# Graph layers with max and sum: the last scan's data goes through PSUM by a ScalarE copy

**Trace summary.** The page is one execution under the profiler, slowest core; times in us unless marked ns, Lnnn a source line. Parts: engine busy times, 40 slices in busy tenths (PEclk is TensorE's granted clock), DMA queues, the critical chain, the costliest instruction groups (busy, mean ns, idle before and its releaser), DMA issues.

```text
span 3735.5 us, 45186 instructions
## 1 busy us (share of the span) xinstructions
PE 1853.9 (50%) x7096; PEld 980.7 (26%) x7096; DVE 2240.7 (60%) x4346; ACT 863.5 (23%) x1716; POOL 2810.4 (75%) x2465
## 2 busy tenths in 40 slices
PE   4980006777767777688888633333333333330000
PEld 1220002222233333332332433333333333330000
DVE  5990007777757777677778744444444444442996
ACT  0003305555533333211111111111111111111432
POOL 5777767777757777677777588888888888887775
PEclk9995558888878888866666555555555555555555
DMA  4619926666668877767777433333333333325995
GB/s 170 217 60 350 318 60 178 190 180 179 188 162 207 212 200 212 183 202 212 206 210 214 101 58 57 58 58 57 54 54 56 56 55 55 53 32 173 367 373 201
DMA packets 547303, 581.75 MB, mean 156 GB/s; under 512 B 332692, under 2 KB 351039, under 8 KB 547246
## 3 DMA queue, kind: packets, MB, share of 16 engines
q1 hardware_dynamic: 215530, 247.18, 22.0%
q10 hardware_dynamic: 212548, 260.06, 20.6%
q0 software_dynamic: 119168, 73.96, 14.1%
HBM read 336.87 MB, written 235.06 MB: 153 GB/s over the span
## 4 chain that ended last, share of the span: by engine, by line
POOL 52%; issue 23%; PE 8%; DMA 7%; DVE 7%; POOLq 1%; ACT 1%; SPq 1%; ACTq 0%; DVEq 0%
POOL work L499 27%; POOL agg L542 17%; POOL y_d L547 8%; PE psum L986 2%; PE psum L985 2%; PE psum L974 2%; DMA work<-table,first_g 2%; DMA work<-xpos,src_g 1%; DVE psum L1356 1%; DVE psum L1341 1%; PE psum L947 1%; DMA xl<-agg 1%; DMA work<-table,last_g 1%; POOLq L187 1%; DMA work<-in_x_dram 1%
## 5 line engine op out<-in xcount | busy, mean ns | idle before, releaser
L542 POOL DMA_INDIRECT agg<-work x392 | 667.0, 1702 | 119.9 <-issue 119.9
L1209 DVE TENSOR_TENSOR_SCAN work<-work,psum 64x512 f32<-64x512 f32 x485 | 606.4, 1266 | 166.9 <-PE psum L986 124.9
L947 PE MATMUL psum<-ident,work 64*128 64x64 f32 x1960 | 243.8, 265 | 781.2 <-DVE work L1209 778.1
L547 POOL DMA_INDIRECT y_d<-work,dst_s x392 | 411.9, 1051 | 149.8 <-issue 118.2
L499 POOL DMA_INDIRECT work<-in_x_dram,dst_g x392 | 382.9, 977 | 143.1 <-issue 118.9
L499 POOL DMA_INDIRECT work<-table,last_g x392 | 374.1, 954 | 139.5 <-issue 116.1
L499 POOL DMA_INDIRECT work<-xpos,src_g x392 | 374.1, 954 | 133.6 <-issue 109.7
L499 POOL DMA_INDIRECT work<-table,first_g x392 | 374.2, 955 | 133.3 <-issue 115.0
L947 PEld LDWEIGHTS psum<-ident,work 64*128 64x128 f32 x1960 | 184.1, 166 | 1101.3 <-issue 1101.3
L1313 DVE TENSOR_TENSOR work<-src_f,work 128x4 int32<-128x4 f32 x98 | 17.5, 179 | 540.3 <-DMA agg<-work 539.2
L985 PE MATMUL psum<-work,ident 128*128 128x512 f32 (+1 forms) x392 | 283.9, 815 | 29.4 <-DVE work L1209 28.7
(11 more groups left out here) (144 smaller groups left out, 3423.2 us busy)
## 6 DMA issues: line engine op xcount, KB each, us to landing
work<-same_d SPq DMA_DIRECT2D x392, 128.0 KB, 3.1
xl<-agg SPq DMA_DIRECT2D x96, 520.0 KB, 8.0
work<-in_x_dram ACTq DMA_DIRECT2D x72, 512.0 KB, 5.3
agg<-fill ACTq DMA_DIRECT2D x49, 520.0 KB
agg<-fill ACTq DMA_DIRECT2D x98, 260.0 KB
xpos<-work ACTq DMA_DIRECT2D x48, 528.0 KB, 5.0
part_d<-work ACTq DMA_DIRECT2D x98, 256.0 KB
table<-work ACTq DMA_DIRECT2D x196, 128.0 KB
```

The costliest lines, as they stand in the source:

```text
L542: gp.indirect_dma_start(agg_d[j % 2][:, :], bass.IndirectOffsetOnAxis(ap=add_i[m % 4][:, j:j + 1], axis=0), ga[m % 4][:, j * G:(j + 1) * G ...
L547: gp.indirect_dma_start(y1_d[:, :], index(dst_s, 3, n, j), yy[u][:, j * F:(j + 1) * F], None, bounds_check=N - 1, oob_is_err=False).then_i ...
L947: last = nc.tensor.transpose(bank[:, j * F:(j + 1) * F], rows_t[0:F, j * P:(j + 1) * P], ident[0:F, 0:F])
L1209: v.tensor_tensor_scan(back(out_[0:F, :], l), back(flags[0:F, :], l), back(data[0:F, :], l), start, ALU.add, ALU.max).then_inc(done, 1)
```

**Old kernel.**

| what | value |
|---|---|
| median of 3 runs | 3729.68 us |
| the profiled execution: its time, its span | 3737.34 us, 3735.5 us |
| POOL busy | 2810.4 us, 75% of the span, 2465 instructions |
| DVE busy | 2240.7 us, 60% |
| PE busy | 1853.9 us, 50% |
| ACT busy | 863.5 us, 23% |
| chain that ended last, by engine | POOL 52%, issue 23%, PE 8%, DMA 7%, DVE 7% |
| chain that ended last, top lines | L499 27%, L542 17%, L547 8% |

**Computes.**

```python
def _edge_conv(x, src, dst, W, b, n_nodes):
    xi = x[dst]
    xj = x[src]
    feat = jnp.concatenate([xi, xj - xi], axis=-1)
    msg = jax.nn.relu(feat @ W + b)
    agg = jax.ops.segment_max(msg, dst, num_segments=n_nodes)
    return jnp.where(jnp.isfinite(agg), agg, 0.0)
...
for W, b in ((W0, b0), (W1, b1), (W2, b2)):
    out = _edge_conv(x, src, dst, W, b, n)
    x = jnp.concatenate([x, out], axis=-1)
x = x.reshape(n, GROWTH, N_BLOCKS + 1)
return jnp.max(x, axis=-1)
...
msgs = edge_attr[:, None] * x[col]
agg = jax.ops.segment_sum(msgs, row, num_segments=x.shape[0])
out = agg @ weight + bias
norm = jnp.linalg.norm(out, axis=-1, keepdims=True)
out = out / jnp.maximum(norm, EPS)
...
x = _layernorm(x + _L0_gnn_ref(...), axis=-1)
x = _layernorm(x + _L1_gnn_ref(...), axis=-1)
```

**Change tried.** In the scatter stage a new ScalarE function, `fill3`, copies the loaded output of layer 2 from SBUF into PSUM bank 7, and the scan reads that bank in place of the SBUF buffer. The bank is filled again once the scan of the chunk before has ended. The by-edge transposes, which alternated between banks 6 and 7, now all use bank 6, and each waits for the maximum of the chunk before in place of the one two before.

```diff
+        p_b3, p_s3 = psum[:, 6, :], psum[:, 7, :]
...
+            def fill3(n, k, u):
+                act.wait_ge(q3["d_in"][u], 48 * k + 48)
+                freed(act, q3["scan"], n, depth=1)
+                act.nop(nofuse=True)
+                act.activation(p_s3[0:F, :], pl[u][0:F, :], ACT.Copy).then_inc(q3["fill"], 1)
...
-            stepped(act, [(project3, 2), (sum3, 4), (square3, 1), (root3, 1)], NCH, 4)
+            stepped(act, [(fill3, 0), (project3, 2), (sum3, 4), (square3, 1), (root3, 1)], NCH, 4)
...
             def by_edge3(n, k, u):
                 w = u % 2
                 pe.wait_ge(q3["scan"], n + 1)
-                freed(pe, q3["gmax"], n)
+                freed(pe, q3["gmax"], n, depth=1)
                 pe.nop(nofuse=True)
-                by_edge(p_b[w], fs[w], q3["gb_ready"])
+                by_edge(p_b3, fs[w], q3["gb_ready"])
...
             def scan3(n, k, u):
                 w = u % 2
                 ve.wait_ge(q3["d_in"][u], 48 * k + 48)
+                ve.wait_ge(q3["fill"], n + 1)
                 freed(ve, q3["gb_ready"], n)
-                scan(3, fs[w], fs[1 - w], pl[u], sn[u], n, q3["scan"])
+                scan(3, fs[w], fs[1 - w], p_s3, sn[u], n, q3["scan"])
...
-                add_max(3, n, gm3[w], byf(p_b[w][:, 0:TPC * F]), 48, q3["gmax"], q3["sub"])
+                add_max(3, n, gm3[w], byf(p_b3[:, 0:TPC * F]), 48, q3["gmax"], q3["sub"])
```

More of the change, by code:

```diff
@@ L360, in build @@
         q12[1].update(sems("q1", "fb_ready ts_ready", "", ""))
-        q3 = sems("q3", "scan gb_ready gmax sub sq var std y_ready yt_ready yts z_ready zs eq eqc "
+        q3 = sems("q3", "fill scan gb_ready gmax sub sq var std y_ready yt_ready yts z_ready zs eq eqc "
                   "add_i sum_ready ga_ready", "d_add", "d_in d_y")
```

**Estimate beforehand.** The prediction took GpSimd's queue to bound the scatter stage: 0.53 us saved in each of 98 chunks, 52 us, less about 1 us for the first copy, took 3729.7 us to about 3678 us, range 3662 to 3694.

**After the run.** Faster: a run takes 1.3% less time than it did.

The median is 3679.74 us (3676.79 to 3685.17, 4 runs) against 3729.2 us for the kernel before in the same sitting: a ratio of 0.9866, 95% interval 0.9849 to 0.9883, or 49.5 us less. The profiled execution has a span of 3678.1 us, where it was 3735.5 us.

A forecast was written before the change was run, and what follows sets the result against it.

The forecast's parts named there:

- GpSimd's queue bounds the stage: Scatter stage, 2100 to 3350 us: GpSimd's scattering transfers wait only for their own issue, 0.3 us each; DVE, ACT, PE have slack.
- the 2.10 us transfer: Accumulating transfer starting 0.56 us into each chunk's last scan: 2.10 us against 1.57 us normally, read as held by the SBUF scan.
- weak point: In layer 2's stage, a 0.95 us gather, not an accumulating transfer, was the evidence that a PSUM scan does not hold GpSimd.
- off the path: Scatter stage: the ScalarE copy of 64x512, about 0.59 us, its tie to scan and single bank would not lengthen the time.
- the slower case that the prediction feared: ScalarE stands at the copy until loads land, exposing 0.59 us per chunk: about 3788 us; chance of slower 0.04.
- The sum: Scatter stage: 0.53 us for each of 98 chunks, 52 us, less about 1 us for the first copy, giving about 3678 us.
- The count: Scatter stage: one held accumulating transfer in each of 98 chunks.
- The price: Gain per chunk in the scatter stage: 2.10 - 1.57 = 0.53 us on the accumulating transfer that starts inside the last scan.
- The term of about 1 us for the first copy: Start of the scatter stage: nothing hides the first ScalarE copy, which costs about 1 us.

**Why the prediction was right, and where its sum was made up differently.**

The main cause of the measured 49.5 us: before, the last scan read both operands from SBUF, and in most chunks one accumulating transfer of GpSimd, whose queue sets the length of the scatter stage, started inside that scan and was held until it ended. With one operand in PSUM it is not held. 86 such transfers were held 0.58 us each before (50 us); after, 88 of them 0.01 us each. GpSimd's time in accumulating transfers fell by 48.7 us, and the stage shortened by 50.9 us.

- The prediction said that GpSimd's queue bounds the stage, with nothing but 0.3 us of issue between transfers. It does so before and after; between 2100 and 3300 us its only new wait on VectorE is 1.0 us in all.
- It read the 2.10 us transfer as held by a scan with both operands in SBUF, and named as its weak point that its case without a hold, inside a scan that reads PSUM, was a gather and not an accumulating transfer. The reading held: with the whole change kept but the scan reading SBUF again, the kernel took as long as before (ratio 1.0006, 0.9996 to 1.0017) and the transfer 2.14 us; with the flags in PSUM in place of the data it was as fast as with the change (3679.03 us).
- It said that the copy, its waits and the single bank lie off the path. That held but for the first copy. ScalarE does stand at the copy until the chunk's loads land, 485 us over the stage, as in the slower case that the prediction feared; but from the 13th chunk on the copy ends about 5 us before its scan, and no wait of GpSimd in the stage is put down to ScalarE. With the copy, its waits and the single bank kept and the scan reading SBUF, the time did not change.
- The sum, 0.53 us for each of 98 chunks less 1 us, came to 51 us (3729.7 - 51 is 3678.7, which it gave as about 3678). Its terms were off in ways that nearly cancel, so that its closeness to the measured 49.5 us is in part luck. The count was too large: 86 accumulating transfers were caught in a scan and not 98, since near the start of the stage the scan caught scatters instead, 6 of them. The price, taken from one row, was too small: the 86 were held 0.58 us each on average, so that 50 us were to be had, and 48.7 us came. The term of about 1 us for the first copy was near: it was 0.69 us from that copy's start to the start of the scan that now waits for it.
- A term was left out: with the accumulating transfer ending earlier, the scatters behind it start at another point of VectorE's work. Before, 87 of them were held 0.18 us by VectorE's comparison of sources (16 us); after, 55 were held 0.10 us by the scaling of the rows and 23 were held 0.39 us by the product with the mask (5.5 + 9 = 14.5 us). All scatters together gained 2.7 us. That balance could have gone the other way: in the kernel before with only its scan put later, 16 scatters that started early in that product, which takes 0.69 us and has two SBUF inputs, were held 0.49 us each.

That it matters where a transfer starts, and not only where the operands lie, is shown by this last kernel. It has no copy; the scan, with both operands in SBUF, was only put behind the sum of squares. It took 3684.73 us against 3735.5 us, and its accumulating transfers took 1.58 us on average.

The Trainium skill, SBUF — State Buffer, "Who interferes with whom", says that a VectorE instruction with two SBUF inputs contends with a GpSimd instruction that reads SBUF. The traces agree for the scan (a hold of 0.58 us), the comparison (0.18 us) and the product (0.39 us). The transfers take their row numbers from an index column in SBUF; that it is this reading which is held is inferred, as no run here tells it from the rest of the transfer's issue. The same page of the Trainium skill, "SBUF: two separate sides", has whichever of the two starts first get the shared pair of ports for its whole instruction, while the other is blocked. For VectorE's instruction the traces agree: a caught accumulating transfer ended 1.39 us after the scan. For GpSimd's they do not: a scan that started 0.43 us behind a transfer of 1.58 us took its ordinary 1.27 us, and of 52 products that a transfer met in their first 0.04 us, in the kernel with the scan put later, 49 took 0.72 to 0.77 us instead of 0.69, so at most 0.08 us more. The measurement decides: as far as these rows go, only an early part of a transfer and VectorE's instruction shut each other out.

**What to carry to other kernels.**

Where GpSimd's issuing of indirect transfers sets the time, look in the timeline for transfers of one kind with two durations, and see which VectorE instruction the long ones start in; if it reads two operands from SBUF, put one of them into PSUM, or move the instruction so that no transfer starts in it. Moving needs no copy, but depends on the rhythm of the two queues, which shifts with the gain itself: some 60 scatters were still held here. With one operand in PSUM no accumulating transfer was held wherever it started, here 0.12 to 0.62 us into the scan, and behind the first one the copies cost nothing that could be measured, on a ScalarE that was busy for 25% of the span. Count the holds over the whole stage, those of the other instructions too, before pricing the change by one row.

**What the runs showed of the hardware that was not expected.**

- The hold ends with VectorE's instruction: accumulating transfers that started 0.56 us and 0.52 us into a scan, in the kernel before and in the one with its copy unread, both ended 1.39 us after the scan did.
- A few hundredths of a microsecond decide. In the kernel with the scan put later, a scatter that started 0.01 us after the product with the mask took its ordinary 1.00 us, and the product 0.73 us where it otherwise takes 0.69 us; a scatter that started 0.05 us after it took 1.51 us, and the product 0.69 us. An accumulating transfer that had started 0.43 us before the scan with two SBUF inputs took its ordinary 1.58 us.
- A scan takes the same 1.27 us with its data in SBUF, its data in PSUM or its flags in PSUM, so the operand's place cannot be read from VectorE's own time.
